# Attention scores in runs of three pairs, and the first row stacks loaded ahead of weights, in a transformer layer on one core

## What was changed

Transposed scores now use three bank pairs (0, 2 and 6) from the fifth pair on, and three pairs are made in a row, then the value products of one or two steps. There are six places for probabilities and four for masked blocks. In batch 0 the low halves of Q and K are split by VectorE straight from PSUM, the rows of Q are stored and read back without waiting for those of K, one half of the K rows is loaded from ScalarE's queue, two weight pairs instead of three go ahead of the first stacks, the small constants are loaded behind them, and the maxima are stored before the second transposed stack is loaded. The last four weight pieces are tested and rounded by VectorE at the start of the first attention, and the choice of the feed-forward is made after all of its scores. The Q projection of the next batch goes to banks 0 and 1, K to 6 and 7.

```diff
-EARLY = 3
+EARLY = 2
-TEST_AT = (1, 3, 5, 7)
-ROUND_AT = (3, 5, 7, 9)
-WARM_UP = 9
+LATE = 4
+WARM_UP = 2
-RING = 4
+RING, RING_C = 6, 4
...
         def bank_qk(n):
-            return (6, 7, 0, 1)[n]
+            return (0, 1, 6, 7)[n]
+        def bank_T(pair):
+            return (0, 2)[pair % 2] if pair < 4 else (0, 2, 6)[(pair - 2) % 3]
...
-            store_rows(0)
-            for g in range(2):
-                load_stacks(0, g, False)
+            for a in range(2):
+                sp.wait_ge(qk_biased, (a + 1) * DT)
+                store_part(a, 0, QKhi_f)
+                sp.wait_ge(qk_split, (a + 1) * DT)
+                store_part(a, 1, QKlo_f)
+            sp.wait_ge(q_stored, 2 * 16)
+            for r1 in range(2):
+                load_q_rows(sp, first_stack, 0, r1, stack_in[0])
+            sp.wait_ge(k_stored, 2 * 16)
+            load_k_rows(sp, first_stack, 0, 0, stack_in[0])
+            load_stacks(0, 1, False)
...
             load_stacks(0, 0, True)
-            load_stacks(0, 1, True)
             store_max(0, 0)
             load_max(0, 0)
+            load_stacks(0, 1, True)
             load_max(0, 1)
...
-                    if first and s in ROUND_AT:
-                        round_piece(BEFORE + ROUND_AT.index(s))
...
-                    if first and s in TEST_AT:
-                        sum_lost(BEFORE + TEST_AT.index(s))
...
+            act.wait_ge(k_stored, 2 * 16)
+            load_k_rows(act, first_stack, 0, 1, stack_in[0])
+            act.dma_start(ID[:], ident).then_inc(consts_in, 16)
+            act.dma_start(SC[:], scales.rearrange("p (n t) -> p n t", n=4)).then_inc(consts_in, 16)
+            for t, src in ((GAM, gamma), (BET, beta), (S3, s3)):
+                act.dma_start(t[:], src.rearrange("(a d) -> a d", a=1).to_broadcast([P, D])).then_inc(consts_in, 16)
...
+            def test_late(n):
+                _, _, raw, i, _ = PIECES[BEFORE + n]
+                dve.wait_ge(pair_in[(BEFORE + n) // 2], 16)
+                halves = raw[:, i, :].bitcast(U16).rearrange("p (m two) -> p m two", two=2)
+                nc.vector.tensor_reduce(LOST[:, BEFORE + n:BEFORE + n + 1], halves[:, :, 0], AX.X,
+                                        ALU.max).then_inc(late_summed, 1)
+            def round_late(n):
+                _, w, raw, i, kts = PIECES[BEFORE + n]
+                dve.wait_ge(late_summed, n + 1)
+                nc.vector.tensor_copy(w[:, i * kts:(i + 1) * kts, :],
+                                      raw[:, i, :].rearrange("p (k m) -> p k m", k=kts)).then_inc(late_rounded, 1)
+            def split_first(n):
+                dve.wait_ge(qk_biased, n + 1)
+                nc.vector.scalar_tensor_tensor(out=QKlo[:, n, :], in0=PS[:, bank_qk(n), :], scalar=BQK[:, n:n + 1],
+                                               in1=QKhi_f[:, n, :], op0=ALU.add, op1=ALU.subtract).then_inc(qk_split, 1)
...
+                if first:
+                    for n in range(LATE):
+                        test_late(n)
+                    for n in range(LATE):
+                        round_late(n)
...
+            def scores_pair(b, p):
+                g, kt = divmod(p // 2, QT)
+                if p % (2 * QT) == 0:
+                    after_stack(pe, b, g, True)
+                if p == 0:
+                    after(pe, max_split, b, 2, 2 if b else 1)
+                    after_units(pe, maxed, b, 2 * (units_of(b) if b else FIRST_UNITS - 1), 2)
+                elif p < 4:
+                    after(pe, exp_done, b, 2 * STEPS, p - 1)
+                elif p > 4:
+                    after(pe, exp_done, b, 2 * STEPS, p - 2)
...
             def attention(b):
-                for s in range(LAG, STEPS):
...
-                    scores_T(b, s)
-                    values(b, s - LAG)
+                done = 0
+                for p in range(2 * LAG, 2 * STEPS):
+                    scores_pair(b, p)
+                    if (p - 2 * LAG) % 3 == 2 or p == 2 * STEPS - 1:
+                        for s in range(done, (p + 1) // 2 - LAG):
+                            values(b, s)
+                        done = (p + 1) // 2 - LAG
...
+                if b == 0:
+                    pe.wait_ge(exp_done, 2 * STEPS)
+                    pe.wait_ge(lost_row_summed, 1)
+                    nc.tensor.matmul(PS[0:1, 7, 0:1], LOST1[:], ONESF[:], start=True, stop=True).then_inc(lost_all_summed, 1)
                 values(b, STEPS - 2)
```

More of the change, by code:

```diff
@@ L96, in build_program @@
     XB = place("x_plus_beta", [P, QT, D], F32, A + 4 * KB)
-    PM = place("diag_probs", [P, 2, QUAD, P], F32, A + 24 * KB)
+    PM = place("diag_probs", [P, QUAD, QUAD, P], F32, A + 24 * KB)
+    PT_more = place("probsT_more", [P, RING - RING_C, QUAD, S], F32, A + 8 * KB)
     QKlo, QKlo_f = both("qk_lo", [P, 2 * DT, S], A + 8 * KB)
@@ L169, in build_program @@
         chunk_in = [sem("chunk_in0"), sem("chunk_in1")]
-        rows_stored, max_stored, out_stored = sem("rows_stored"), sem("max_stored"), sem("out_stored")
+        q_stored, k_stored = sem("q_stored"), sem("k_stored")
+        max_stored, out_stored = sem("max_stored"), sem("out_stored")
         consts_set, masks_set = sem("consts_set"), sem("masks_set")
@@ L174, in build_program @@
         lost_row_summed, lost_all_summed = sem("lost_row_summed"), sem("lost_all_summed")
+        late_summed, late_rounded = sem("late_summed"), sem("late_rounded")
         flag_set = sem("flag_set")
@@ L264, in bank_qk, with probs @@
         def bank_qk(n):
-            return (6, 7, 0, 1)[n]
+            return (0, 1, 6, 7)[n]
+        def bank_T(pair):
+            return (0, 2)[pair % 2] if pair < 4 else (0, 2, 6)[(pair - 2) % 3]
         START_BANKS = (0, 4)
+        def probs(s):
+            r = s % RING
+            return PT[:, r, :, :] if r < RING_C else PT_more[:, r - RING_C, :, :]
         def masked(s):
             if s == 0:
-                return PT[:, RING - 1, 0, :].rearrange("p (j q) -> p j q", j=QUAD)
-            return PM[:, s % 2, :, :]
+                return PT[:, RING_C - 1, 0, :].rearrange("p (j q) -> p j q", j=QUAD)
+            return PM[:, s % 4, :, :]
         CHUNKS = 2 * HT + 2 * 2 * HT + QT * 4
@@ L289, in build_program, with first_stack, load_q_rows, load_k_rows @@
                   for i in range(raw.shape[1])]
-        BEFORE = len(PIECES) - len(TEST_AT)
-        N_CONSTS = 6
+        BEFORE = len(PIECES) - LATE
+        N_CONSTS = 5
+        def first_stack(rows):
+            return ST_f[rows, 0, 0, :, :]
+        def load_q_rows(engine, stack, group, r1, landed):
+            engine.dma_start(stack(slice(r1, P, 2))[:, 0:2, :].rearrange("m pair s -> m (pair s)"),
+                             qk_rows[0, group].rearrange("side d part e -> (side d part) e")).then_inc(landed, 16)
+        def load_k_rows(engine, stack, group, r1, landed):
+            for r2 in range(2):
+                engine.dma_start(stack(slice(2 * r1 + r2, P, 4))[:, 2:4, :].rearrange("m pair s -> m (pair s)"),
+                                 qk_rows[1, group, :, :, r2, :].rearrange("side d e -> (side d) e")).then_inc(landed, 16)
         @block.sync
@@ L298, in _ @@
             sp.dma_start(WV[:], wvT.rearrange("(t p) m -> p t m", p=P)).then_inc(v_w_in, 16)
[L299 to L303, removed]
+            sp.dma_start(BV[:], bv.rearrange("(a d) -> a d", a=1).to_broadcast([P, D])).then_inc(bv_in, 16)
             def load_rows(stack, group, landed):
                 for r1 in range(2):
[L308 to L312, removed]
+                    load_q_rows(sp, stack, group, r1, landed)
+                    load_k_rows(sp, stack, group, r1, landed)
             def load_stacks(b, group, transposed):
@@ L327, in load_stacks @@
                 if group == 0 and not transposed:
-                    after(sp, rows_stored, b, 4 * 16, 4 * 16)
+                    after(sp, q_stored, b, 2 * 16, 2 * 16)
+                    after(sp, k_stored, b, 2 * 16, 2 * 16)
                 if not transposed:
@@ L357, in store_rows, with store_part @@
                         after(sp, done, b, 2 * DT, (a + 1) * DT)
-                        sp.dma_start(qk_rows[a].rearrange("g side d part (pair s) -> part (g side d) pair s", pair=2)[part],
-                                     values[:, a * DT:(a + 1) * DT, :]).then_inc(rows_stored, 16)
+                        store_part(a, part, values)
+            def store_part(a, part, values):
+                sp.dma_start(qk_rows[a].rearrange("g side d part (pair s) -> part (g side d) pair s", pair=2)[part],
+                             values[:, a * DT:(a + 1) * DT, :]).then_inc((q_stored, k_stored)[a], 16)
             def chunks(b, first, count, source):
@@ L472, in _ @@
             sp.wait_ge(out_stored, 16 * (B - 1 + QT))
-            sp.wait_ge(rows_stored, 4 * 16 * B)
+            sp.wait_ge(q_stored, 2 * 16 * B)
+            sp.wait_ge(k_stored, 2 * 16 * B)
             sp.wait_ge(max_stored, 2 * 16 * B)
@@ L498, in masks @@
```

(91 more changed lines are left out.)

12 lines of the change are left out of this document (5 added, 7 removed).

## What the kernel has to compute

```python
qk = jnp.einsum('bhqd,bhkd->bhqk', q, k) / sqrt(512)
p  = softmax(qk) * triu(ones((512, 512)))
z  = jnp.einsum('bhqk,bhkd->bhqd', p, v)
x  = layernorm(x + (layernorm(x + z) * gamma + beta))
h  = silu(lin(x, w1, s1)) * lin(x, w2, s2)       # 256 -> 1024
h  = gelu(lin(h, h1, s3)); h = gelu(lin(h, h2, s4))
x  = layernorm(x + lin(h, w3, s5))               # 1024 -> 256
```

## The kernel as it stood

| what | value |
|---|---|
| median of 3 runs | 1218.53 us (1216.33 to 1222.75) |
| the profiled execution: its time, its span | 1220.53 us, 1218.8 us |
| TensorE busy | 1167.4 us (96%) |
| VectorE, ScalarE, GpSimd busy | 772.8, 505.9, 562.9 us |
| chain that ended last | TensorE 86%, DMA 4%, GpSimd 3%, VectorE 3%, issue 3% |
| TensorE busy in 0 to 20, 20 to 40, 40 to 60, 60 to 80 us | 14.61, 5.93, 11.12, 12.86 us |
| granted clock there, and in 80 to 100, 100 to 110 us | 0.98, 0.50, 0.50, 0.50; 0.81, 1.00 |
| DMA share in 0 to 20, 20 to 40, 40 to 60, 60 to 80 us | 0.92, 0.80, 1.03, 0.72 |

### Its profile

How to read it: one execution, slowest core, us unless ns; L and a number is a source line. 1 busy time by engine, 2 the same in 40 slices (tenths; PEclk the granted TensorE clock), 3 DMA queues, 4 the chain that set the end, 5 groups by cost and what they waited for, 6 DMA issues and landing times.

```text
span 1218.8 us, 18416 instructions
## 1 busy us (share of the span) xinstructions
PE 1167.4 (96%) x7335; PEld 807.9 (66%) x7335; DVE 772.8 (63%) x1138; ACT 505.9 (42%) x676; POOL 562.9 (46%) x505
## 2 busy tenths in 40 slices
PE   5579999999999999999999999999999999999997
PEld 3244677757775677856777477765778567775886
DVE  3927666477646776477774776567764777738513
ACT  5257511664127621385115741176313852156311
POOL 4238522465225642376224752256422663246433
PEclk8559999999999999999999999999999999999999
DMA  8961421413244222243214232341322431232000
GB/s 290 326 175 37 140 70 42 121 50 128 64 89 105 87 88 72 54 106 139 70 37 115 60 124 70 89 106 70 104 72 54 106 137 54 55 71 72 1 1 18
DMA packets 44892, 111.72 MB, mean 92 GB/s; under 512 B 8000, under 2 KB 19648, under 8 KB 44736
## 3 DMA queue, kind: packets, MB, share of 16 engines
q1 hardware_dynamic: 40624, 98.68, 28.5%
q10 hardware_dynamic: 4176, 11.80, 2.9%
HBM read 88.95 MB, written 21.50 MB: 91 GB/s over the span
## 4 chain that ended last, share of the span: by engine, by line
PE 86%; DMA 4%; POOL 3%; issue 3%; DVE 3%; SPq 1%; ACT 0%; POOLq 0%; ACTq 0%; DVEq 0%
PE PS L1114 53%; PE PS L1031 9%; PE PS L1000 6%; PE PS L1050 5%; PE PS L945 4%; PE PS L1057 3%; PE PS L962 2%; PE PS L1063 2%; DVE neg_max L728 2%; POOL diag_probs L503 2%; DMA max_rows_d<-max_rows 1%; DMA s_b<-s_dram 1%; DMA x_tok<-x_dram 1%; POOL rstd L516 1%; PE PS L1079 1%
## 5 line engine op out<-in xcount | busy, mean ns | idle before, releaser
L720 DVE TENSOR_REDUCE neg_max<-PS 128x3 f32<-128x1536 f32 x168 | 257.5, 1575 | 65.6 <-PE PS L1000 65.6
L629 ACT ACTIVATE probsT<-PS 128x1024 f32<-128x1024 f32 x256 | 248.0, 1021 | 84.7 <-PE PS L1031 84.7
L490 POOL TENSOR_TENSOR hidA_lo<-hidA_full,hidA_hi 128x512 fp32r<-128x512 f32 x128 | 174.0, 1360 | 231.9 <-DVE hidA_hi L912 186.8
L1114 PE MATMUL PS<-hidA_hi,g 128*128 128x512 f32 x512 | 205.6, 402 | 0.4 <-POOL hidA_lo L490 0.4
L1114 PE MATMUL PS<-hidC_hi,g 128*128 128x512 f32 x512 | 203.9, 398 | 0.0
L1114 PE MATMUL PS<-hidA_lo,g 128*128 128x512 f32 x512 | 200.0, 391 | 0.0
L1114 PE MATMUL PS<-hidC_lo,g 128*128 128x512 f32 x512 | 199.8, 390 | 0.0
L503 POOL TENSOR_TENSOR diag_probs<-probsT,mask 128x512 f32<-128x512 f32 x120 | 157.0, 1313 | 61.3 <-PE PS L1114 31.1
L490 POOL TENSOR_TENSOR hidC_lo<-hidC_full,hidC_hi 128x512 fp32r<-128x512 f32 x64 | 82.3, 1287 | 198.9 <-DVE hidC_hi L912 198.9
L1031 PE MATMUL PS<-stacks 66*128 66x512 f32 x512 | 154.7, 424 | 7.1 <-DMA stacks<-max_rows_d 6.9
L652 ACT ACTIVATE hidC_full<-PS,scales 128x512 f32<-128x512 f32 x64 | 44.2, 690 | 240.0 <-PE PS L1114 240.0
(11 more groups left out here) (120 smaller groups left out, 1606.4 us busy)
## 6 DMA issues: line engine op xcount, KB each, us to landing
stacks<-qk_rows SPq DMA_DIRECT2D x124, 256.0 KB
stacks<-qk_rows SPq DMA_DIRECT2D x248, 128.0 KB
qk_rows<-qk_hi SPq DMA_DIRECT2D x16, 512.0 KB, 2.6
qk_rows<-qk_lo SPq DMA_DIRECT2D x16, 512.0 KB, 3.4
xT_sb<-xT_dram SPq DMA_DIRECT2D x8, 512.0 KB, 4.2
g_raw<-h1T_dram ACTq DMA_DIRECT2D x4, 1024.0 KB, 13.3
g_raw<-h2T_dram ACTq DMA_DIRECT2D x4, 1024.0 KB, 17.8
x_tok<-x_dram SPq DMA_DIRECT2D x8, 512.0 KB, 5.3
```

Of the source, the lines that this page charges most:

```text
L490: nc.gpsimd.tensor_tensor(lo[:, m, :], full[:, m, :], hi[:, m, :], ALU.subtract).then_inc(lo_done, 1)
L629: nc.scalar.activation(PT[:, s % RING, 2 * pair:2 * pair + 2, :], PS[:, 2 * pair:2 * pair + 2, :], ACT.Exp, scale=SCALE).then_inc(exp_done, 1)
L720: nc.vector.tensor_reduce(NEGM[:, group // 2, at + lo:at + hi], PS[:, 3 * side:3 * side + hi - lo, :], AX.X, ALU.max, negate=True).then_in ...
L1114: ins = nc.tensor.matmul(out, d if swapped else w, w if swapped else d, start=(k == 0 and part == 0), stop=(k == kts - 1 and part == 1))
```

## Measured

Run time stayed within half a per cent, down by 0.39%.

The changed kernel took 1215.09 us (median of 16 runs, 1210.77 to 1216.63) against 1219.59 us of the kernel before, measured beside it: a ratio of 0.9961, 95% interval 0.9948 to 0.9974. It is 4.5 us faster where 15 us were forecast, and the time lies above the range of 1192 to 1213 us.

The account below looks back on a forecast made before the run. The prediction took the kernel after its start to be bound by TensorE. From 1218.5 us it subtracted 4 (start), 4 (first attention) and 7 (steady attention), giving 1203.5 us, with 1192 to 1213 us in 8 cases of 10.

Parts of the forecast that it names:

- steady attention: Attention after the first: pairs of scores in threes make 10 turns where there were 14, saving 7 us over 8 batches.
- the 0.19 to 0.4 us assumed: TensorE's attention: assumed cost of each turn between scores and value products, 0.19 us of it on entry.
- 1.94 us of a 2.25 us step: Steady attention: ScalarE's two exponentials take 1.94 us, so it can follow a 2.25 us step with little to spare.
- the strongest to a slower kernel: Attention: bursts of exponentials make 80 turns wait 0.4 us for bank pairs, 32 us, ending near 1236 us; slower: 0.04.
- The start: Before the first exponential: maxima and first rows move ahead in the queues, so that exponential comes earlier, saving 4 us.
- the first attention: First attention: four roundings leave GpSimd and four tests leave ScalarE, VectorE takes both up, saving 4 us.
- the 70 us assumed: The start: the weights remain as the limit, so the first exponential comes at about 70 us instead of 74.25 us.

## Looking back

### Why the prediction was wrong

**The step that failed** is the one on steady attention: making three pairs of scores in a row saves TensorE four turns an attention between scores and value products, and these were counted at their full TensorE price, 7 us over 8 batches, because the chain of waits ran through TensorE almost without a gap. The price was right. With GpSimd relieved of the additions of beta and of the roots for three of four token tiles, the threes made the kernel 8.7 us faster (1196.49 against 1212.48 us, less 7.25 us that the start and the added places bring; 7.6 us by the length of a batch), and one turn saved is worth 0.33 us, inside the 0.19 to 0.4 us assumed. What was wrong is that in the full kernel this time lay on the path that sets the end. There the threes brought nothing: a batch took 143.25 us against 143.09.

**The main cause of the outcome:** attention is paced by the layer norms as much as by TensorE. For each token tile VectorE computes a variance, GpSimd a root, VectorE a normalized row and a second variance, GpSimd a second root, VectorE a last row, and only then does VectorE take the next tile; between these GpSimd makes the masked blocks that TensorE needs. This loop takes 9.65 and 9.30 us per tile, four steps of attention, with threes, and 9.68 and 9.28 us before. TensorE needed 4 x 2.345 = 9.38 us for the same steps before and 8.9 us after. It got ahead of a loop that didn't move, and the chain of waits passed to GpSimd and VectorE. With the loop cut (VectorE no longer waiting for the roots of three of four tiles, GpSimd's work all there) the changed kernel took 1198.22 us (0.9821 of the kernel before) instead of 1215.09 (0.9961), and a batch 141.49 us.

**It was to be seen before.** TensorE's few waits were read as "TensorE sets the pace". In the timeline of GpSimd of the kernel before, the first roots of three token tiles stand as far apart in the second attention:

```profile
243.49 0.72 POOL L516 TENSOR_TENSOR rstd<-var_plus_eps,minus_half 128x1 f32<-128x1 f32 x1 [0.35 <-DVE var_plus_eps L781]
...
253.17 0.72 POOL L516 TENSOR_TENSOR rstd<-var_plus_eps,minus_half 128x1 f32<-128x1 f32 x1 [1.23 <-DVE var_plus_eps L781]
...
262.45 0.73 POOL L516 TENSOR_TENSOR rstd<-var_plus_eps,minus_half 128x1 f32<-128x1 f32 x1
```

They are 9.68 and 9.28 us apart, beside TensorE's 9.38. This alone doesn't say which of the two holds the other. But with additions and roots left out, that kernel too became 5.5 us faster, 1212.48 us. The loop and TensorE stood level, and the forecast looked only at the engine named in the chain. The only other engine weighed was ScalarE, 1.94 us of a 2.25 us step. That held: in the changed kernel with that work left out TensorE waits for an exponential once an attention, some 0.34 us, and not 0.4 us in each of ten turns, the way that was named as the strongest to a slower kernel.

**The start and the first attention**, forecast at 4 + 4 us, came near the forecast in sum, but not in their parts, so the nearness is partly luck. With the old order of the scores put back and all else as changed, the kernel took 1210.73 us against 1217.98, 7.25 us less. About 2.6 of these lie in the later batches (142.72 against 143.09 us each). In the profiled executions of these two kernels 7.26 us are gained up to the first batch's feed-forward: the first exponential starts at 68.10 us instead of 74.25, 6.15 us earlier where 4 were forecast, and the first attention behind it is only 1.1 us shorter where 4 were forecast. GpSimd lost its roundings there, but in the changed kernel's first attention the chain still runs through GpSimd's masks and roots from 96 us on. The weights do set the first exponential, at 66.7 to 68.8 us in all kernels with the new start, a little earlier than the 70 us assumed. The new start also makes two matmuls ahead of the first projection instead of nine (WARM_UP in the diff); what that is worth was not tried.

**The threes as they stand cost** rather than nothing: 1215.09 us is 0.9961 of the kernel before, 1210.73 us without them 0.9935, some 3 us (the intervals just overlap; 0.53 us a batch in the traces). One difference is in VectorE's 32 normalizations of x, which take 1.09 us on average with threes and 0.89 us without, so more of them fall beside GpSimd's work; that they make up the 0.53 us is not shown.

**Two of my own theories fell on the way.** That GpSimd's idle waits before each root were the loss: with the roots put later the waits in the middle went, but TensorE then waited 1.9 us a batch at the end for the last tile, and the kernel took 1217.95 us, 0.9998 of the kernel before. And that the loop has a fixed length: without the additions of beta, 3.2 us of GpSimd work a batch, the kernel took 1202.92 us. In the loop of 9.30 us GpSimd idles for only 1.23 us; without the additions it has less to do, and the same loop takes 8.18 us. And VectorE's operations get shorter. The trace shows the latter: a normalization takes 1.34 us beside a mask and 0.41 us alone, and a product of z takes 1.17 us where it starts after a mask and 0.48 us where it starts before one. How much of the loop's length is this stretching, no run separates. The Trainium skill, page "SBUF — State Buffer", section "Who interferes with whom", states that a VectorE instruction in a two-port mode contends with GpSimd, that one with two SBUF inputs contends with a GpSimd instruction that reads SBUF, and that whoever issues first has the shared ports for the whole instruction while the other is blocked. The trace agrees: that normalization starts 0.07 us after the mask and ends at 239.44 us, 0.15 us after it, and the mask that starts 0.16 us after a product of z takes 1.48 us instead of 1.3. Which mode an instruction ran in, no trace here shows.

For the price of a turn the Trainium skill names a possible cause: "TensorEngine Tiling (Array Packing)", section "Key Properties", says that a change of tiling mode drains TensorE. The 0.33 us a turn, between scores over 66 rows and value products in four 32-column tiles, agree with that; no run here separates a drain from other costs of the turn.

### What to carry to other kernels

An engine that hardly ever waits need not be alone on the path: before pricing a saving on it, measure the period of every loop between the other engines over the same stretch (here root to root, 9.3 to 9.7 us against 9.4 us) and take the larger one as the floor. Work moved later in an in-order queue to fill a wait can move the wait to the end of the stage. Where GpSimd and VectorE share a stage, removing operations on one can shorten those of the other, as here (VectorE 790.7 to 769.3 us), so such a chain should be tried and not summed from mean durations.

### What the runs showed of the hardware

The granted clock came back at different times with the same start. TensorE stood at half clock (0.50) after a start with gaps. Here are stretches of 5 us (PE, PEld, DVE, ACT, POOL busy, granted clock, DMA share, GB/s), first of the changed kernel, then of the one with the old order of scores, then of the kernel before.

```profile
65.00:70.00 5.00, 2.24 (x5) 1.64 (x6) 0.83 (x1) 4.60 (x8) 3.49 (x5) 0.50 1.06 367
70.00:75.00 5.00, 5.00 (x20) 2.44 (x23) 3.08 (x4) 2.89 (x4) 2.56 (x2) 0.50 0.33 106
75.00:80.00 5.00, 4.93 (x68) 2.75 (x61) 3.27 (x6) 3.77 (x4) 2.27 (x2) 0.98 0.49 114
```

```profile
70.00:75.00 5.00, 5.00 (x17) 2.85 (x20) 3.19 (x3) 3.89 (x5) 2.56 (x2) 0.50 0.54 174
75.00:80.00 5.00, 5.00 (x37) 2.26 (x32) 3.97 (x7) 1.94 (x2) 1.93 (x2) 0.50 0.09 29
80.00:85.00 5.00, 5.00 (x58) 2.76 (x52) 0.00 (x0) 3.13 (x4) 1.90 (x2) 0.89 0.88 191
```

```profile
85.00:90.00 5.00, 5.00 (x54) 2.63 (x47) 0.00 (x0) 3.80 (x5) 2.29 (x3) 0.74 0.82 183
```

In both of the first two TensorE was busy from 70 us on, yet the full 2.4 GHz returned near 75 us in one and near 81 us in the other; in the kernel before it was near 88 us. VectorE split the first batch's x2 at 122.08 and 125.12 us in the first two. The runs of the changed kernel at a mean clock of 0.977 took 1210.8 us, and those at 0.972 to 0.976 took 1213.9 to 1216.6 us. This scatter of a few microseconds may come from the start; no run shows it.
